# LayerNorm's 1/sqrt as a power on GpSimd, and 24 pairs of keys and values of layer 1 made during layer 0's expert search

## What was changed

Two parts. First, the seed and the three Newton steps are replaced by one function on GpSimd: it adds epsilon, takes the power -0.5 and does one Newton step, six instructions; VectorE keeps only mean and variance, and signals each tile. Second, keys and values of head pairs 3 and 7 of batches 4 to 15 of layer 1 (24 pairs) are made on TensorE between the rounds of the search, copied by ScalarE, stored in HBM, and loaded back in the third phase. The weights of layer 1 are loaded at the end of the first phase, not in the second. Which 33 pairs of layer 2 are made early is changed too (from 12 batches to 6), and the timetable has new numbers throughout.

```diff
+EARLY1 = [8 * b + g for b in range(4, B) for g in (3, 7)]
+EARLY2 = [8 * b + g for b in (5, 8, 11) for g in (5, 6, 7)] + list(range(8 * B - 24, 8 * B))
-    def stats(self, v, t):
+    def stats(self, v, l, t):
         k = t % 4
...
-        self.st_at[k] = self.mv_at[t] = v.did(v.e.bn_aggr(self.mv[:, t, :], self.st6[:, k, :]))
-
-    def seed(self, v, l, t0, t1):
+        v.e.bn_aggr(self.mv[:, t, :], self.st6[:, k, :]).then_inc(self.sig(LAYERS[l] + "var"), 1)
...
-        v.did(v.e.tensor_scalar(u, self.mv[:, t0:t1, 1], EPS, None, ALU.add))
-        v.settle()
-        v.did(v.e.tensor_scalar(w.bitcast(U32), u.bitcast(U32), 1, None, ALU.logical_shift_right))
-        v.settle()
-        v.e.tensor_scalar(y.bitcast(I32), w.bitcast(I32), -1.0, float(0x5F3759DF), ALU.mult,
-                          ALU.add).then_inc(self.sig(LAYERS[l] + "seed"), 1)
-    def newton(self, g, l, n, t0, t1):
+    def deviation(self, g, l, t0, t1):
         y, u, w = self.rs[:, t0:t1], self.lt[:, 0, t0:t1], self.lt[:, 1, t0:t1]
-        g.wait_ge(self.sig(LAYERS[l] + "seed"), n + 1)
-        for i in range(3):
-            g.did(g.e.tensor_tensor(w, y, y, ALU.mult))
...
+        g.wait_ge(self.sig(LAYERS[l] + "var"), t1)
+        g.did(g.e.tensor_scalar(u, self.mv[:, t0:t1, 1], 1.0, EPS, ALU.mult, ALU.add))
+        g.settle()
+        g.did(g.e.tensor_tensor(y, u, self.half[:, 0:t1 - t0], ALU.pow))
+        g.settle()
+        g.did(g.e.tensor_tensor(w, y, y, ALU.mult))
+        g.settle()
+        g.did(g.e.tensor_tensor(w, w, u, ALU.mult))
+        g.settle()
+        g.did(g.e.tensor_scalar(w, w, -0.5, 1.5, ALU.mult, ALU.add))
+        g.settle()
+        g.e.tensor_tensor(y, y, w, ALU.mult).then_inc(self.sig(LAYERS[l] + "rs"), 1)
...
 # Layer0Attention.sync, at its end
+        load_cross(c, sp, 1)
 # Layer0Experts.sync
-        load_cross(c, sp, 1)
...
+        for i, m in enumerate(EARLY1):
+            sp.wait_ge(sig("f_kev"), i + 1)
+            sp.e.dma_start(c.kv_d[0][i], self.KV[i % 4]).then_inc(sig(f"f_kes{i % 4}"), 16)
...
 # Layer0Experts.scalar
+        def early(i):
+            if i >= 4:
+                s.wait_ge(sig(f"f_kes{i % 4}"), 16 * (i // 4))
+            s.wait_ge(sig("f_kep"), i + 1)
+            s.e.activation(self.KV[i % 4], c.ps[:, 5 + i % 3, :], ACT.Copy).then_inc(sig("f_kev"), 1)
...
 # Layer0Experts.tensor
+        def early():
...
+            p.wait_ge(c.sig("w1"), 64)
+            p.wait_ge(sig(f"f_kc{j % 2}"), 16 * (j // 2 + 1))
+            p.wait_ge(sig("f_xT"), B)
+            p.wait_ge(sig("f_kev"), i - 2)
+            bank = ps[:, 5 + i % 3, :]
+            keys_of(p, bank[:, 0:256], self.CX[j % 2], wk, m % 8)
+            values_of(p, bank[:, 256:512], self.CX[j % 2], wv, m % 8).then_inc(sig("f_kep"), 1)
...
+        for _ in range(3):
+            early()
         take()
...
         for n in range(16):
             k = 1 if n == 0 else 3
             take()
             mm(ps[:, (n + 1) % 2, 0:k], self.BLK, self.cnts[:, 0:k], ...)
...
+            early()
...
+        while made < len(EARLY1):
+            early()
         take()
...
 # CrossAttention.steps: layer 1 now loads keys and values back too
+        steps[p + "load_k"] = steps[p + "load_v"] = [((m,), 2 * m + at) for m in self.early]
```

More of the change, by code:

```diff
@@ L30 @@
     ("a", "add c0 c1 c2 consts exp fold foldp idb inv max n0 n1 norm oT outp par pt0 pt1 pvp q qp rs "
[2 rows of a table removed]
[2 rows of a table added]
            "xTp xgT xgp xn0 xn1 xn2 xn3 ys"),
-    ("c1", "add best c0 c1 cut inv kept neg norm oT prp pt pvp qk qkp rs sc scaled seed small sp sum "
+    ("c1", "add best c0 c1 cut inv kept lk0 lk1 lv0 lv1 neg norm oT prp pt pvp qk qkp rs sc scaled var small sp sum "
            "tp v vp weight xT xTp z"),
[3 rows of a table removed]
[3 rows of a table added]
 )
@@ L173, in __init__ @@
         self.RB = sb("RB", [128, 24 * 256])
-        self.W, self.means = sb("W", [128, 21552]), sb("means", [128, 3, 4])
+        self.W, self.means = sb("W", [128, 21544]), sb("means", [128, 3, 4])
         self.wide = sb("wide", [128, 2, D], BF16)
@@ L177, in __init__ @@
         self.onf, self.onb = sb("onf", [128, 128]), sb("onb", [65, 128], BF16)
+        self.half = sb("half", [128, 8])
         self.mU = sb("mU", [128, 128], BF16)
@@ L185, in __init__ @@
         self.xs_d = [nc.dram_tensor(f"expert_in{i}", (n * 128, D), F32).ap() for i, n in enumerate((62, 23))]
+        self.kv_d = [nc.dram_tensor(f"keys_values{i}", (len(e), 128, 512), F32).ap() for i, e in enumerate((EARLY1, EARLY2))]
         self.mask_d = nc.dram_tensor("mask_terms", (B, S), BF16).ap()
         self.tiny_d = nc.dram_tensor("mask_tiny", (B, 1), F32).ap()
-        self.st_at = [0] * 4
-        self.mv_at = [0] * NT
-    def stats(self, v, t):
+        self.st_at = [None] * 4
@@ L195, in stats @@
+    def stats(self, v, l, t):
         k = t % 4
-        v.wait_ge(v.own, self.st_at[k])
+        if self.st_at[k]:
+            v.wait_ge(*self.st_at[k])
         v.did(v.e.bn_stats(self.st6[:, k, :], self.x[:, t, :]))
         v.settle()
-        self.st_at[k] = self.mv_at[t] = v.did(v.e.bn_aggr(self.mv[:, t, :], self.st6[:, k, :]))
-    def seed(self, v, l, t0, t1):
-        y, u, w = self.rs[:, t0:t1], self.lt[:, 0, t0:t1], self.lt[:, 1, t0:t1]
-        v.wait_ge(v.own, max(self.mv_at[t0:t1]))
-        v.did(v.e.tensor_scalar(u, self.mv[:, t0:t1, 1], EPS, None, ALU.add))
-        v.settle()
-        v.did(v.e.tensor_scalar(w.bitcast(U32), u.bitcast(U32), 1, None, ALU.logical_shift_right))
-        v.settle()
-        v.e.tensor_scalar(y.bitcast(I32), w.bitcast(I32), -1.0, float(0x5F3759DF), ALU.mult,
-                          ALU.add).then_inc(self.sig(LAYERS[l] + "seed"), 1)
@@ L212, in newton @@
-    def newton(self, g, l, n, t0, t1):
-        y, u, w = self.rs[:, t0:t1], self.lt[:, 0, t0:t1], self.lt[:, 1, t0:t1]
-        g.wait_ge(self.sig(LAYERS[l] + "seed"), n + 1)
-        for i in range(3):
-            g.did(g.e.tensor_tensor(w, y, y, ALU.mult))
[L218 to L228, removed]
+        self.st_at[k] = self.sig(LAYERS[l] + "var"), t + 1
@@ new lines, in stats, with constants @@
+        v.e.bn_aggr(self.mv[:, t, :], self.st6[:, k, :]).then_inc(self.sig(LAYERS[l] + "var"), 1)
+    def constants(self, g):
+        g.did(g.e.memset(self.half[:], -0.5))
+    def deviation(self, g, l, t0, t1):
+        y, u, w = self.rs[:, t0:t1], self.lt[:, 0, t0:t1], self.lt[:, 1, t0:t1]
+        g.wait_ge(self.sig(LAYERS[l] + "var"), t1)
[10 more added lines that the diff above has]
+        g.e.tensor_tensor(y, y, w, ALU.mult).then_inc(self.sig(LAYERS[l] + "rs"), 1)
@@ L238, in barrier @@
         e.wait_ge(self.sig("barrier"), 5 * n)
-        e.met = {}
+        e.met, self.st_at = {}, [None] * 4
     def clear(self, g, phase):
@@ L343, in gpsimd @@
         g.e.iota(self.pari, [[0, 2]], base=0, channel_multiplier=1).then_inc(sig("a_consts"), 1)
-        c.newton(g, 0, 0, 0, 2)
+        c.constants(g)
+        c.deviation(g, 0, 0, 2)
         g.e.memset(self.ZT, 0.0).then_inc(sig("a_zero"), 1)
@@ L369, in out @@
             if b % 4 == 3 and b + 1 < B:
-                c.newton(g, 1, b // 4, 2 * b - 6, 2 * b + 2)
-        walk(self.order, {"measure": lambda b: c.newton(g, 0, b, 2 * b, 2 * b + 2), "spread": spread, "scale": scale,
+                c.deviation(g, 1, 2 * b - 6, 2 * b + 2)
+        walk(self.order, {"measure": lambda b: c.deviation(g, 0, 2 * b, 2 * b + 2), "spread": spread, "scale": scale,
                           "out": out})
@@ L384, in measure @@
                 loaded(t)
-                c.stats(v, t)
-            c.seed(v, 0, 2 * b, 2 * b + 2)
+                c.stats(v, 0, t)
         def norm(b):
@@ L417, in out @@
                 v.wait_ge(sig("a_add"), t + 1)
-                c.stats(v, t)
-            if b % 4 == 3:
-                c.seed(v, 1, 2 * b - 6, 2 * b + 2)
+                c.stats(v, 1, t)
         measure(0)
@@ L608, in __init__ @@
         self.YS = w2.many(2, 4, D)
+        self.CX, self.KV = [self.XG[i][:, 0:2, :] for i in range(2)], [self.HT[:, i, :] for i in range(4)]
+        self.early_b = sorted({m // 8 for m in EARLY1})
     def hidden_bank(self, e, j):
@@ L630, in sync, with context @@
         c, sig, a = self.c, self.c.sig, self.c.a
+        def context(j):
+            sp.e.dma_start(self.CX[j % 2], c.cv[:, :, 256 * self.early_b[j]:256 * self.early_b[j] + 256]
+                           ).then_inc(sig(f"f_kc{j % 2}"), 16)
         sp.e.dma_start(self.Wg, a["WgT"].rearrange("(k p) e -> p k e", p=128)).then_inc(sig("f_wg"), 16)
+        context(0)
+        context(1)
         xnv = self.xn_d.rearrange("(t p) c -> p t c", p=128)
@@ L653, in sync @@
                        a["w8T"].bitcast(U8).rearrange("(k p) n -> p k n", p=128)).then_inc(sig("f_mk"), 16)
+        for i, m in enumerate(EARLY1):
+            sp.wait_ge(sig("f_kev"), i + 1)
+            sp.e.dma_start(c.kv_d[0][i], self.KV[i % 4]).then_inc(sig(f"f_kes{i % 4}"), 16)
```

(92 more changed lines are left out.)

## The computation

```python
def _layernorm(x, axis=-1, eps=1e-05):
    m = jnp.mean(x, axis=axis, keepdims=True)
    v = jnp.var(x, axis=axis, keepdims=True)
    return (x - m) / jnp.sqrt(v + eps)

# layer 0, feed-forward: each of 8 experts takes its top 512 of 4096 rows
scores = (x_flat @ Wg.T).T
top_vals, token_idx = jax.lax.top_k(scores, capacity)
token_w = jax.nn.softmax(top_vals, axis=-1)
...
# layer 1, attention: keys and values come from the context alone, not from x
q = (x @ Wq).reshape(b, t, H, D).transpose(0, 2, 1, 3)
k = (mem_keys @ Wk).reshape(b, s, H, D).transpose(0, 2, 1, 3)
v = (mem_values @ Wv).reshape(b, s, H, D).transpose(0, 2, 1, 3)
...
topk_vals = jax.lax.top_k(scores, TOPK)[0]
...
x = x + _L0_xattn_ref(_layernorm(x, axis=-1), ...)
x = x + _L0_ffn_ref(_layernorm(x, axis=-1), ...)
x = x + _L1_xattn_ref(_layernorm(x, axis=-1), ...)
... # layers 1, 2 and 3 in the same way, eight LayerNorms in all
```

## Baseline

| | before |
|---|---|
| median of three runs | 3407.11 us |
| profiled execution | 3416.32 us |
| its span in the profile | 3414.5 us |
| TensorE busy | 3056.8 us (90%) |
| VectorE busy | 2639.9 us (77%) |
| ScalarE busy | 2367.1 us (69%) |
| GpSimd busy | 2187.7 us (64%) |
| chain that ended last | VectorE 32%, TensorE 25%, GpSimd 10%, ScalarE 9%, issue 6%, DMA 3% |

### Profiler output for the unedited kernel

How to read it: one execution, slowest core, us unless ns; L and a number is a source line. 1 busy time by engine, 2 the same in 40 slices (tenths; PEclk the granted TensorE clock), 3 DMA queues, 4 the chain that set the end, 5 groups by cost and what they waited for, 6 DMA issues and landing times.

```text
span 3414.5 us, 64074 instructions
## 1 busy us (share of the span) xinstructions
PE 3056.8 (90%) x19271; PEld 2175.7 (64%) x19271; DVE 2639.9 (77%) x9773; ACT 2367.1 (69%) x7233; POOL 2187.7 (64%) x4151
## 2 busy tenths in 40 slices
PE   8999946968989999999999999999999989798994
PEld 5666624546766676676666676666666655576784
DVE  5666655537999999999999999999999965455244
ACT  6777711106889999999989999889989876243121
POOL 5666602435877887887887888887887765104226
PEclk9999977988989999999999999999999999899898
DMA  3220041453100000000000000000000011101798
GB/s 126 88 84 20 7 165 49 130 132 122 54 28 4 4 4 7 5 4 8 8 6 9 7 6 9 7 6 9 7 6 6 14 32 41 41 22 49 224 284 289
DMA packets 133183, 181.47 MB, mean 53 GB/s; under 512 B 11971, under 2 KB 110300, under 8 KB 132700
## 3 DMA queue, kind: packets, MB, share of 16 engines
q1 hardware_dynamic: 120422, 152.19, 13.8%
q0 software_dynamic: 12288, 25.18, 2.7%
q10 hardware_dynamic: 128, 0.00, 0.0%
HBM read 119.52 MB, written 56.24 MB: 51 GB/s over the span
## 4 chain that ended last, share of the span: by engine, by line
DVE 32%; PE 25%; POOL 10%; ACT 9%; issue 6%; DMA 3%; SPq 1%; POOLq 0%; ACTq 0%; DVEq 0%
DVE s_W L1384 6%; DVE s_W L1388 4%; DVE s_W L1370 3%; DVE s_W L1366 3%; PE ps L1593 2%; DVE s_W L1401 2%; POOL s_W L1306 2%; DVE s_W L1375 2%; PE ps L1551 2%; PE ps L1627 2%; PE ps L1605 2%; PE ps L1560 2%; POOL s_W L1310 2%; PE ps L1617 2%; PE ps L1566 1%
## 5 line engine op out<-in xcount | busy, mean ns | idle before, releaser
L1306 POOL TENSOR_SCALAR s_W<-s_W 128x256 f32<-128x256 f32 x512 | 588.2, 1149 | 75.9 <-ACT s_W L1477 28.1
L1384 DVE MATCH_REPLACE8 s_W<-s_W 128x256 f32<-128x256 f32 x1024 | 409.5, 406 | 0.0
L1593 PE MATMUL ps<-s_W 64*128 64x256 f32 x2048 | 362.7, 431 | 28.7 <-DVE s_x L1741 10.9
L1388 DVE MAX8 s_W<-s_W 128x8 f32<-128x256 f32 x1024 | 379.1, 410 | 0.0
L1310 POOL TENSOR_TENSOR s_W<-s_W 128x256 f32<-128x256 f32 x512 | 365.5, 735 | 20.5
L1605 PE MATMUL ps<-s_idf,s_W 128*128 128x128 f32 x2048 | 328.6, 283 | 26.4 <-ACT s_W L1494 19.7
L1511 ACT ACTIVATE s_W<-ps 128x512 f32<-128x512 f32 x512 | 306.2, 598 | 38.0 <-PE ps L1605 33.9
L1605 PEld LDWEIGHTS ps<-s_idf,s_W 128*128 128x128 f32 x2048 | 229.5, 142 | 156.9 <-issue 105.0
L1503 ACT ACTIVATE s_W<-ps,s_W 128x256 f32<-128x256 f32 x512 | 239.6, 478 | 82.7 <-DVE s_W L1401 81.5
L1485 ACT ACTIVATE s_W<-s_W 128x256 f32<-128x256 f32 x512 | 257.6, 512 | 38.7 <-POOL s_W L1310 35.3
L1331 POOL TENSOR_SCALAR s_W<-s_W 128x256 f32<-128x256 f32 x512 | 250.6, 503 | 45.9 <-DVE s_W L1406 45.9
(11 more groups left out here) (395 smaller groups left out, 8157.0 us busy)
## 6 DMA issues: line engine op xcount, KB each, us to landing
s_W<-in_ctxT SPq DMA_DIRECT2D x76, 256.0 KB, 2.8
s_RA<-in_L_expert SPq DMA_DIRECT2D x36, 514.0 KB, 5.3
s_RC<-in_L_expert SPq DMA_DIRECT2D x18, 514.0 KB, 5.8
keys_values<-s_W SPq DMA_DIRECT2D x33, 256.0 KB, 2.0
s_W<-keys_values SPq DMA_DIRECT2D x66, 128.0 KB, 2.1
s_RC<-expert_in SPq DMA_DIRECT2D x31, 256.0 KB, 4.4
expert_in<-s_W SPq DMA_DIRECT2D x4, 1280.0 KB, 6.3
expert_out<-s_RB SPq DMA_DIRECT2D x20, 256.0 KB, 5.2
```

Source lines behind the costliest of these rows:

```text
L1306: at.append(g.did(g.e.tensor_scalar(cm[:, h, :], sc[:, h, :], sm[:, 48 + 8 * h + 7:48 + 8 * h + 8], NEG, ALU.is_lt, ALU.mult)))
L1384: cut_at.append(v.did(v.e.match_replace(out=cut[:, h, :], in_to_replace=m8[rnd][h], in_values=cut[:, h, :], imm_value=-3e38)))
L1388: i = v.e.max(m8[rnd + 1][h], cut[:, h, :])
L1593: i = mm(out[:, h, 0:256], q[64 * h:64 * h + 64, :], k[64 * h:64 * h + 64, :], start=True, stop=not first)
```

## Measured

The edit saved 1.6% of the run time.

The changed kernel takes 3351.26 us (median of eight runs, 3348.07 to 3357.22) against 3406.17 us before: ratio 0.9838, 95% interval 0.9827 to 0.9848, 55 us faster. In the profiled executions the spans are 3414.5 and 3351.9 us. The marks are instructions that both kernels have.

A forecast was written before the change was run, and what follows sets the result against it. It took the search as latency-bound between VectorE and TensorE, the long phase as throughput-bound. About two thirds of 54 and 45 us, about 40 us off, against +3 us in the search: likeliest 3370 us, range 3340 to 3400.

The forecast's parts named there:

- TensorE's 45 us: Third phase: keys and values of 24 pairs moved out, at 1.89 us of TensorE each, save 45 us in all.
- two thirds: Share of VectorE's 54 and TensorE's 45 us expected to show, since waits grow once three engines are equally full.
- Neither engine alone sets the period: Long phase of layers 1 and 2: VectorE and TensorE both give up about 3%; ScalarE, busy 364 of 400, does not.
- VectorE's 54: Three VectorE instructions removed per pair of tiles, 1.06 us together, 51 times in 1600 us: 54 us, 3.4%.
- The price of a pair, 1.89 us: TensorE's cost of one pair's keys and values: 2 x 383 + 4 x 282 ns.
- GpSimd has slack, 328 of 400 us busy: GpSimd loses half its small instructions; price of a power unknown there, but it has slack; no gain was counted.
- The sum for the third phase, 40 us: About two thirds of the 54 and 45 us savings were expected to show: about 40 us off.
- from head pair 32 on, where both savings act: Most of the about 40 us was to come from head pair 32 onwards, with VectorE and TensorE both relieved.
- The search, +3 us: Search for top 512 rows: pairs fit the 2.22 us idle time, but waiting copies may cost a few us: +3.
- the denser work would keep the clock up: Search: idle time holds a 1.89 us pair if denser work keeps TensorE's clock at 2.4 GHz.
- A wait on transfers was foreseen: Search: copies that wait for the stores behind them may cost a few us.

## Review

### Why the prediction was right in direction and off in its parts

The main cause of the 55 us is the power on GpSimd, not the moved pairs: put alone into the kernel before, it took the time from 3405.8 to 3333.8 us, 72 us, while with the pairs moved and the seeds put back the kernel took 3429.9 us. The gain came through both engines. With the power on GpSimd and the three seed instructions still run on VectorE, to no use, the kernel took 3376.0 us: 28 of the 72 us were left, which are GpSimd's part, and the other 42 to 44 came with VectorE's relief. In the third phase, between items 64 and 255 of layer 1 (an item is 128 queries and two heads; 1522.8 us before), the power gave 48.7 us. There the profiles give 23.0 to GpSimd's shorter work and 25.7 to VectorE's relief; as the profiled execution of before is 10 us above its median, the 23.0 may be too high.

The forecast was 3370 us, between 3340 and 3400; the measured 3351.26 lies inside, in part by luck. Of TensorE's 45 us two thirds, 30 us, were to show, and 8 did. GpSimd's 23 us in the third phase and the 14 us of the first phase were not in the sum, and made up for that. By steps:

- *"Neither engine alone sets the period"; TensorE's 45 us would show beside VectorE's 54.* Wrong for TensorE. The busy shares, 379 and 383 of 400 us, looked alike, but the reliefs were not worth the same: with the power in place, moving the 24 pairs alone gave 8.1 us in that stretch, where VectorE's three instructions gave 25.7. Over the whole kernel the pairs gave nothing (3347.9 us without them, 3351.3 with them), because the search lost more; with the large stores put on the queue later the kernel took 3338.7 us, and then they gave 9.3. The price of a pair, 1.89 us, was near (2.00 us in the search), though it was added up from six matmuls, while the trace records twelve for each pair, which overlap.
- *GpSimd has slack, 328 of 400 us busy, so its shorter work was given no gain.* This is the step that failed most. Half the instructions gave 28 us over the kernel, up to 23.0 of them in the stretch, and two Newton steps more, with VectorE free of the seed, made the stretch 75.4 us longer and the kernel 3466.2 us. GpSimd is in the loop of every item (VectorE finds the largest scores, GpSimd removes the rest, ScalarE takes the exponential, GpSimd blends, VectorE inverts) and does its program in order, so a Newton chain can delay the next item. Its idle time is mostly one wait, that for ScalarE ahead of the blend: 83.7 of the 143 idle us in the 800 from 1400 in the kernel before. That the delay reaches the end through this loop is read from the program's order, not isolated by a run. It is not the only path: of the 23.0 us, 12.6 are VectorE's own busy time, whose same instructions took less beside a shorter GpSimd.
- *The sum for the third phase, 40 us.* It came to 57.7 us, mis-sized, and the prediction's words do not yield its number either: two thirds of 54 and 45 together would be 66, of either alone 36 or 30.
- *Where it would show: from head pair 32 on, where both savings act.* It did show there, 49.5 of the 57.7 us, but not for that reason: the power alone, without any moved pair, gave 48.7 us in the same stretch.
- *The search, +3 us.* It cost 11.6 us. That the denser work would keep the clock up held in the rounds: the granted clock was 1.00 against 0.50, and a round took 2.60 us. A wait on transfers was foreseen, but at the wrong place and too small: not the copies waited, but TensorE, 13.69 us, for a load of context that stood behind 5 MB on SyncE's queue; the granted clock fell with it, to 0.52 in the 3.4 us behind. With the large stores spread between the small ones the wait went, and the kernel took 3338.7 us.
- *Left out: the first phase, 14.4 us.* The prediction does not mention it. TensorE is nearly full there (busy 336.6 of the 345 us from 60 us on, before), but GpSimd's Newton chain stands ahead of the scaling that TensorE waits for. By the end of the first batch 6.0 us were gained, and about 0.6 us in each later one. Of the 6.0, only 1.8 were there at the first matmul of the scores; the rest came as eight of these matmuls took 1.65 us until 31 us before, and only until 24 us after, and 0.92 us later on. Why they became faster sooner is not shown. With the power alone the phase ended at 420.7 us instead of 432.5; with the three seed instructions run to no use beside it at 424.3, so most of it (8.2 of 11.8 us) is GpSimd's part; with three Newton steps after the power at 445.5.

The parts, by medians: power alone -72.0 us; new timetable, other early pairs of layer 2 and the earlier weights +14.1 (3333.8 to 3347.9, these three not told apart); moved pairs +3.3. That is -54.6 in all, against -54.9 measured.

### What to carry to other kernels

A busy share near 95% on two engines does not say that both bound the period, and one of 82% does not say that an engine has slack: where engines hand an item round in a fixed order, take work from one engine at a time and measure. Put a removed instruction back with its result unused to learn what it cost by itself. Before work is moved into an idle stretch, look at what stands on the queue ahead of its loads: here the order on one queue cost 12.6 us, more than the 8 us that the moved pairs gave in the third phase.

### What the runs showed of the hardware that was not expected

The three seed instructions on two elements a partition are far dearer where GpSimd is busy. From 1000 to 2600 us two of them took 374 and 410 ns on average; the same ones before 420 us, where GpSimd stands waiting for their result (31.0 us in the first of the lines below), took 170 ns. Groups before 420 us, kernel before:

```profile
L217 POOL TENSOR_TENSOR s_lt<-s_rs 128x2 f32<-128x2 f32 (+1 forms) x57 | 11.2, 196 | 33.9 <-DVE s_rs L209 31.0
...
L205 DVE TENSOR_SCALAR s_lt<-s_mv 128x2 f32<-128x2 f32 (+1 forms) x19 | 4.3, 228 | 0.7
...
L207 DVE TENSOR_SCALAR s_lt<-s_lt 128x2 uint32<-128x2 uint32 (+1 forms) x19 | 3.2, 170 | 0.6
L209 DVE TENSOR_SCALAR s_rs<-s_lt 128x2 int32<-128x2 int32 (+1 forms) x19 | 3.2, 170 | 0.6
```

The single instructions of the same trace show what the extra time is. Of the 240 on two tiles, the 59 with no GpSimd instruction beside them took 169 to 172 ns. 126 took more than 250 ns, and 125 of these ended 20 to 27 ns after a GpSimd instruction beside them had ended, as here (1501.72 and 1501.74 us):

```profile
1500.78 0.94 POOL L1331 TENSOR_SCALAR s_W<-s_W 128x256 f32<-128x256 f32 x2
...
1501.32 0.42 DVE L209 TENSOR_SCALAR s_rs<-s_lt 128x2 int32<-128x2 int32 x1
```

So the price of such an instruction goes by the GpSimd instruction that it runs beside: the third one of the seed took 420 to 424 ns in the 45 cases beside GpSimd's scaling (L1331) alone and 571 to 580 ns in the four beside its wide addition (L1310). The Trainium skill, page "SBUF — State Buffer", section "Who interferes with whom", says that `tensor_scalar` on VectorE can enter a mode that takes the port pair shared with GpSimd, when its operands meet the conditions, and that whichever of the two issues first then holds the pair for its whole instruction while the other is blocked. The trace agrees in this: the slow ones last until GpSimd's instruction has ended. That the port is what they wait for is not isolated by a run.

A power on GpSimd takes 722 ns for two elements a partition and 1682 ns for eight, where a multiplication of two takes about 195 ns (means in the kernel after). On GpSimd it stands in place of two Newton steps, eight such small instructions.

On the order of transfers the Trainium skill, page "DMA: Bandwidth & Descriptors", section "Queues, rings and completion order", says that each DMA engine consumes a ring's descriptors in their order. The trace agrees as far as it goes: the context issued behind the large transfers came 6.9 us after its issue, where the median is 2.9, and with them moved the wait was gone. Whether the order in the rings or the load on the engines made it late, no run separates.
